# First chunk of x in one transfer ahead of the query weights, and the query weights split one place sooner

### What is the reference?

```python
# x is (2, 2048, 256) float32; H = 8 query heads, KV = 2 key heads, D = 64
qg = x @ Wq                      # (256, 1024): queries and gates
q, gate = qg[..., :H*D], qg[..., H*D:]
k, v = x @ Wk, x @ Wv
q, k = rope(q), rope(k)          # the first 16 of 64 dimensions of a head
attn = softmax(q @ k.T / sqrt(D))          # per head; 4 query heads share a key head
out = ((attn @ v) * silu(gate)) @ Wo
x = layernorm(x + out)
h = bitlinear(x, w_fc) + g * (x @ v_lr.T @ fast_b.T @ u.T)
x = layernorm(x + bitlinear(relu(h) ** 2, w_proj))
```

### What was edited?

SyncE loads chunk 0 of x in one transfer of 512 columns, before the first half of the query weights; before, it was two transfers of 256 columns with those weights between them. The first semaphore of x goes away. ScalarE rounds the query weights after the copy of `("kv", 2, 1)`, one banked job sooner, and DVE subtracts after row maximum 3, one sooner.

```diff
@@ loads on SyncE
-            sp.dma_start(xT_sb[:, :, 0:HALF], xT_v[:, :, 0:HALF]).then_inc(x_first_loaded, 16)
+            load_x(0)
             load_q(0)
-            sp.dma_start(xT_sb[:, :, HALF:CHUNK], xT_v[:, :, HALF:CHUNK]).then_inc(x_loaded[0], 16)
             for n in range(1, KEYCH):
                 load_x(n)
             load_q(1)
@@ project_kv on TensorE
-                if n == 0 and half == 0:
-                    pe.wait_ge(x_first_loaded, 16)
-                elif n < SPLIT_FROM:
+                if n < SPLIT_FROM:
                     pe.wait_ge(x_loaded[n], 16)
@@ round_part on ScalarE
                     act.wait_ge(x_loaded[item[1]], 16)
-                    if item[1] == 0:
-                        act.wait_ge(x_first_loaded, 16)
@@ what ScalarE rounds after which job
-                      ("ka", 0, 1): [lambda: round_part(("wq",))],
+                      ("kv", 2, 1): [lambda: round_part(("wq",))],
@@ VectorE
             for j in range(PASSES):
                 reduce_max(0, j)
-                if j == 4:
+                if j == 3:
                     split_part(("wq",))
```

More of the change, by code:

```diff
@@ L305, in layer_kernel @@
         x_loaded = [sem(f"x_loaded{i}") for i in range(KEYCH)]
-        x_first_loaded = sem("x_first_loaded")
         tables_loaded = sem("tables_loaded")
```

### What does the profiler show before the change?

The page is one execution under the profiler, slowest core; times in us unless marked ns, Lnnn a source line. Parts: engine busy times, 40 slices in busy tenths (PEclk is TensorE's granted clock), DMA queues, the critical chain, the costliest instruction groups (busy, mean ns, idle before and its releaser), DMA issues.

```text
span 240.8 us, 3519 instructions; the slowest of 8 cores (239.7 to 240.8 us)
## 1 busy us (share of the span) xinstructions
PE 225.0 (93%) x1170; PEld 139.8 (58%) x1170; DVE 182.5 (76%) x303; ACT 157.5 (65%) x283; POOL 146.4 (61%) x128
## 2 busy tenths in 40 slices
PE   0898988999999999999999999999999999999991
PEld 0677887875554544544454445554466556399981
DVE  1167887946997668899989987886858489668686
ACT  0386656689677886798868795867587266385250
POOL 6005497725757754589972869988665986333130
PEclk9999999999999999999999999999999999999999
DMA  5991000034000000002000020000200000000001
GB/s 154 180 318 56 3 0 1 4 72 138 3 1 0 0 3 1 0 0 87 0 3 1 0 88 3 0 0 0 87 3 0 0 0 5 0 0 4 0 22 65
DMA packets 6082, 7.85 MB, mean 33 GB/s; under 512 B 704, under 2 KB 4432, under 8 KB 6064
## 3 DMA queue, kind: packets, MB, share of 16 engines
q1 hardware_dynamic: 5392, 7.03, 10.3%
q10 hardware_dynamic: 672, 0.59, 1.0%
HBM read 7.10 MB, written 0.52 MB: 32 GB/s over the span
## 4 chain that ended last, share of the span: by engine, by line
PE 67%; POOL 9%; DVE 9%; issue 5%; ACT 4%; DMA 4%; SPq 1%; POOLq 0%; ACTq 0%; DVEq 0%
PE ob L609 22%; PE pairs L596 14%; PE pairs L597 11%; PE pairs L566 5%; DMA xT_sb<-in_xT 4%; PE pairs L732 2%; PE pairs L747 2%; POOL w_low L1201 2%; POOL q_low L1196 2%; POOL turns L1172 2%; DVE sums_probs L1512 2%; PE side L703 1%; PE side L619 1%; DVE qa L1594 1%; DVE absd L1484 1%
## 5 line engine op out<-in xcount | busy, mean ns | idle before, releaser
L969 ACT ACTIVATE sums_probs<-pairs 128x512 f32<-128x512 f32 (+1 forms) x96 | 67.6, 740 | 38.1 <-PE pairs L597 37.8
L1220 POOL TENSOR_TENSOR sums_probs<-sums_probs 128x512 f32<-128x512 f32 x52 | 68.2, 1311 | 26.8 <-ACT sums_probs L969 25.4
L1512 DVE TENSOR_REDUCE sums_probs<-sums_probs 128x512 f32<-128x1536 f32 (+1 forms) x32 | 58.8, 1838 | 11.6 <-ACT sums_probs L969 7.8
L609 PE MATMUL ob<-sums_probs,v_sb 128*64 128x512 f32 x256 | 61.8, 604 | 0.0
L596 PE MATMUL pairs<-qa,ka 128*128 128x512 f32 x128 | 54.5, 426 | 0.4 <-ACT sums_probs L969 0.2
L597 PE MATMUL pairs<-qb,kb 65*128 65x512 f32 x128 | 50.6, 395 | 0.0
L1484 DVE CUSTOM_DVE_ANT_0 absd<-pairs,absd 128x512 f32<-128x512 f32 x48 | 31.3, 688 | 19.5 <-ACT absd L942 19.4
L596 PEld LDWEIGHTS pairs<-qa,ka 128*128 128x128 f32 x128 | 24.2, 189 | 31.6 <-issue 24.6
L609 PEld LDWEIGHTS ob<-sums_probs,v_sb 128*64 128x64 f32 x256 | 15.6, 136 | 27.3 <-issue 23.3
L597 PEld LDWEIGHTS pairs<-qb,kb 65*128 65x128 f32 x128 | 24.4, 190 | 4.0
L942 ACT ACTIVATE absd<-pairs 128x512 f32<-128x512 f32 x48 | 26.1, 598 | 0.0
(11 more groups left out here) (228 smaller groups left out, 395.5 us busy)
## 6 DMA issues: line engine op xcount, KB each, us to landing
xT_sb<-in_xT SPq DMA_DIRECT2D x3, 512.0 KB, 12.9
w_nat<-in_w_fc SPq DMA_DIRECT2D x2, 512.0 KB, 4.6
w_nat<-in_w_proj SPq DMA_DIRECT2D x2, 512.0 KB, 3.2
xT_sb<-in_xT SPq DMA_DIRECT2D x2, 256.0 KB, 7.2
wqg_sb<-in_wq SPq DMA_DIRECT2D x2, 256.0 KB, 10.0
wqg_sb<-in_wq SPq DMA_DIRECT2D x1, 512.0 KB, 11.2
wo_sb<-in_wo SPq DMA_DIRECT2D x1, 512.0 KB, 11.6
xT_sb<-in_x SPq DMA_DIRECT2D x2, 256.0 KB, 4.1
```

The costliest lines, as they stand in the source:

```text
L609: mm = nc.tensor.matmul(ob[hd * D:(hd + 1) * D, :], v_sb[:, t, kv * D:(kv + 1) * D], probs(n)[:, hd * CHUNK:(hd + 1) * CHUNK], start=(t == ...
L969: nc.scalar.activation(probs(n)[:, i * width * CHUNK:(i + 1) * width * CHUNK], source, ACT.Exp, scale=float(D) ** -0.5).then_inc(probs_rea ...
L1220: nc.gpsimd.tensor_tensor(total, total, part, ALU.add).then_inc(sum_a, 1)
L1512: nc.vector.tensor_reduce(sums_probs[:, SUM_SLOTS[k % 2], CHUNK:2 * CHUNK], parts, AX_X, ALU.add).then_inc(sum_b, 2)
```

### What were the times without the change?

| what | before |
|---|---|
| time, median of 3 runs | 243.82 us (243.55 to 244.0) |
| the profiled execution: its time, and span | 242.57 us, 240.8 us |
| spans of the eight cores | 239.7 to 240.8 us |
| PE busy | 225.0 us (93%) |
| DVE busy | 182.5 us (76%) |
| ACT busy | 157.5 us (65%) |
| POOL busy | 146.4 us (61%) |
| chain that ended last, largest shares | PE 67%, POOL 9%, DVE 9%, issue 5% |
| DMA packets | 6082, of them 4432 under 2 KB |

### Faster or slower?

Run time went up by 0.52%.

The kernel became slower: 245.53 us median after the change against 244.72 us before in the same comparison, a ratio of 1.0052 (95% interval 1.0032 to 1.0071), so about 1.3 us (0.8 to 1.7). The ratio compares the undisturbed runs alone, while the medians are over all 20 runs of each kernel and so lie only 0.8 us apart: in some runs a whole die is slowed, and those reached 272 us with both kernels.

The account below looks back on a forecast made before the run. Arriving inputs bound the kernel up to about 16 us, and TensorE is nearly always busy from 20 us. Waits 0.90 + split 0.2 = 1.1 us, less 0.1 for gaps closing elsewhere: 1.0 us saved, 242.8 us (80% range 242.0 to 243.9).

Parts of the forecast that it names:

- The step that failed: Start, load of x: one transfer with 2 KB rows lands near 5.6 us, like the old first half of 1 KB rows.
- The step on TensorE's waits: TensorE before the query turns: waits of 0.38 us for x's second half and 0.52 us for ScalarE's rounding go, together 0.90 us.
- The split of the query weights: Moved into ScalarE and DVE gaps, it shortens TensorE's 0.87 us wait by at most 0.6 us; 0.2 us counted.
- The way to a slower kernel: Larger x transfer lands by bytes, about 2 us later; query turns start about 1 us later; 244.6 us; slower: chance 0.12.

### Why was the prediction wrong?

It forecast 242.8 us, 1.0 us faster; the kernel is 0.52% slower, about 1.3 us. Its base, 243.82 us, was a median of 3 runs; over 20 runs the kernel before has 244.72 us, so 0.9 of the 2.7 us between forecast and result are the base and not the change.

**The main cause.** The first chunk of x, as one transfer of 512 KB with other loads issued right behind it, lands 2.4 to 2.9 us later than its first half did (two kernels with this transfer, medians of eight cores), TensorE's first job starts with it, and no part of that is made up. The first matmul moved from 5.1 to 8.0 us by the median of the cores, the turns of the first queries from 14.8 to 17.8 us. With the transfer changed alone the kernel was 0.68% slower (0.34 to 1.03%). With the loads left alone and only the first job made to wait for the second half of x, it was 2.5% slower, and there each core's span was the start of its query turns plus 225.0 to 225.4 us, the same remainder as in the kernel before (224.8 to 225.7 us).

**The step that failed: "one x transfer with 2 KB rows has as many rows as the old first half, so it should land near the same 5.6 us".** It landed at 6.9 to 9.4 us, median 8.0. The step rested on "A 2 KB row thus costs about what a 1 KB row costs", read out of two stretches of one core, with 163 GB/s before 11.4 us and 343 GB/s after. That factor of two is that core's: over the eight cores the medians of the two stretches are 247 and 294 GB/s, and one core has 260 and 272. In the stretch that counts, from 2 to 5 us, the cores moved 239 GB/s by the median with the 1 KB rows and 246 GB/s with the 2 KB rows.

Two things stood against the step. First, the bytes: with the chunk in two transfers of 1 KB rows, both ahead of the query weights and both waited for, x landed at 8.7 us by the median, and in one transfer of 2 KB rows, with the split left where it was, at 7.5 us. Larger rows in one transfer do help, by about 1.2 us; they do not make the second 256 KB free. Second, and not thought of at all, the company: with no other load issued but the key/value weights until x had landed, the same transfer let TensorE start at 5.7 us by the median, only 0.6 us later than the first half did before, with the query weights behind it. The other 1.8 us and more of the delay come with the loads issued right behind it, or beside it on the other queue. Whether they are this core's loads or those of its neighbours was not taken apart.

The Trainium skill ("DMA: Bandwidth & Descriptors", Queues, rings and completion order) says that each DMA engine goes round between the queues it has work for, and that a later transfer of the same queue may finish its writes before an earlier one. The trace agrees in outcome: on one core some 0.5 MB of other loads had moved 1 us before x let TensorE start, an estimated 0.18 MB or more of them issued behind it on its own queue.

**The step on TensorE's waits** (0.38 us for the second half of x and 0.52 us for the queries' rounding, both to go, 0.90 us in all) read the rows of one core for the kernel. The two waits were there on core 1 alone, the latest core of that execution; on the other seven the query job followed within 0.4 us and the rest at once, but for 0.20 us on one of them. They did go, and there was almost nothing to gain by it: from the first matmul to the turns it takes 9.8 us after and 9.7 us before, by the medians.

**The split of the query weights**, moved one place sooner into gaps of ScalarE and VectorE, was right in kind and under-sized. The prediction gave it 0.2 us at the end, out of up to 0.6 us at a TensorE wait of 0.87 us, for fear that GpSimd's chain would hold it up. The whole wait went, on all eight cores, and GpSimd's chain moved with it: counted from the query turns, its last product of the front came 0.7 us sooner. With this part alone the spans behind the query turns shrank from 225.1 to 224.4 us, and the kernel was 0.38% faster (0.01 to 0.75%). In the whole change the same 224.4 us stands; it pays for a part of the late x.

**The way to a slower kernel** that the prediction named, the transfer landing by bytes, about 2 us later, had the right direction and was too small in each size. The landing moved by 2.9 us, partly through the loads behind it, which it did not name, and the query turns started 3.0 us later where it had 1 us, since it still took the two waits of core 1 off. That its 244.6 us, 0.8 us over its base, come near the measured 1.3 us is in part luck: the delay was taken too small, but so was the split's gain, and the spread over the cores, which it did not weigh, hid a part of the delay. A slower kernel had 0.12 of the chance, too little for a claim that rested on two stretches of one core.

**Why 3 us of start became only 1.3 us of time.** The split gives 0.7 back, and in the profiled executions the median core's span grew by 2.4 us, about what this leaves. Over all undisturbed runs the median core went from 240.3 to 242.1 us, by 1.8, and the slowest of a run from 242.3 to 243.6 us, by 1.3. The time is that of the slowest of eight cores, and before, some core was often late anyway: the slowest lay 2.0 us over the median core, after the change 1.5 us. The runs of before in these figures are from another comparison than those of after, so the last tenths are not firm. The profiled execution of before, at 242.57 us, lay 2.1 us under that kernel's median of 244.72 us, one in which no core was late, so the two profiles set side by side overstate the change.

### What carries over to other kernels?

A transfer that starts the first job should hold only what that job needs; merging it with a later piece for larger rows makes the job wait for both. Loads issued right behind it can delay it, but holding them back has its own price: no load order tried here beat that of before, and with everything held until x had landed the kernel took 248.28 us in its one run, since the query weights then came late. Do not take a transfer rate from a stretch in mid-flow for the first microseconds. Where the time is that of the slowest core, look at the same few rows on all cores before counting a wait as removable, and look for one early event whose distance to the end is constant: here the eight cores of one profile per kernel showed a gain of 0.7 us from the split that the times alone could hardly tell from nothing.

### What did the hardware show unexpectedly?

- TensorE's pace at the start. The first eight matmuls took 3.4 to 3.8 us in every kernel and on every core, whether they began at 4.5 or at 12.2 us, and the next eight, where they followed at once, 1.9 to 3.2 us; later groups of the same shape take 1.89 us, about half of 3.75. Behind a wait of 2.99 us the slow pace was back for 3.78 us and part of another group; behind a wait of 1.84 us in another run the eight took 1.99 us. The granted clock of core 4 after, from 9.36 to 12.90 us, reads 1.00 all the same:

```profile
9.36:12.90 3.54, 3.54 (x8) 2.83 (x9) 2.05 (x3) 0.99 (x2) 0.00 (x0) 1.00 0.92 270
```

  The ratio of two is that of TensorE's two clock levels, 1.2 and 2.4 GHz, but no row here shows the lower one, so that this is the clock is inferred from the matmuls' durations and not shown. The Trainium skill ("TensorE: Matmul & The Clock Gate", Seeing it yourself) warns that clock events in a trace can be unreliable; the row fits that. It made no difference between before and after, since both pay it once; a load order that leaves a gap behind the first job can pay it twice.
- The same load lands very unevenly over the cores: in one execution of the changed kernel the same transfer let the first matmul start at 6.89 us on one core and at 9.36 us on another, and over the undisturbed runs of the kernel before, single cores' spans reach from about 239 to over 243 us. What makes a core late in a given run was not found.
